# Another order of the key maxima, query projection and key projection in the opening stage of a fused attention and feed-forward kernel

## What was changed

The steps of FIRST get another order; the steps themselves, START, SCHEDULE and all functions are as before. MX 0 and MX 1 now stand ahead of QY 1. From there on the maxima stand in pairs between the other steps: before QY 3 stand 14 of the 26 instead of 7, and one pair, not a single one, follows each of K 0 to K 4 (up to MX 25). K 5 now stands behind MT, with K 6. As banks go by the place in the list, they are dealt out anew too.

```diff
 FIRST = [
     ("V", 0), ("SQ", 1), ("V", 1), ("RW", 1), ("QM", 1), ("V", 2), ("V", 3), ("TN", 1), ("CH", 0), ("RW", 2),
-    ("V", 4), ("QS", 0), ("QY", 1), ("MX", 0), ("TN", 2), ("MX", 1), ("RW", 3), ("MX", 2), ("QY", 2), ("MX", 3),
-    ("V", 5), ("MX", 4), ("TN", 3), ("MX", 5), ("V", 6), ("MX", 6), ("QY", 3), ("MX", 7), ("MX", 8), ("MX", 9),
-    ("MX", 10), ("MX", 11), ("MX", 12), ("K", 0), ("MX", 13), ("K", 1), ("MX", 14), ("K", 2), ("MX", 15), ("K", 3),
-    ("MX", 16), ("K", 4), ("MX", 17), ("K", 5), ("MX", 18), ("MX", 19), ("MX", 20), ("MX", 21), ("MX", 22),
-    ("MX", 23), ("MX", 24), ("MX", 25), ("MT", 0), ("K", 6),
+    ("V", 4), ("QS", 0), ("MX", 0), ("MX", 1), ("QY", 1), ("MX", 2), ("MX", 3), ("TN", 2), ("RW", 3), ("MX", 4),
+    ("MX", 5), ("V", 5), ("MX", 6), ("MX", 7), ("QY", 2), ("MX", 8), ("MX", 9), ("TN", 3), ("MX", 10), ("MX", 11),
+    ("V", 6), ("MX", 12), ("MX", 13), ("QY", 3), ("MX", 14), ("MX", 15), ("K", 0), ("MX", 16), ("MX", 17), ("K", 1),
+    ("MX", 18), ("MX", 19), ("K", 2), ("MX", 20), ("MX", 21), ("K", 3), ("MX", 22), ("MX", 23), ("K", 4), ("MX", 24),
+    ("MX", 25), ("MT", 0), ("K", 5), ("K", 6),
 ]
```

## What the kernel has to compute

```python
k = (key @ Wk.T + bk).reshape(b, lk, H, DH)      # key = value = ctx_1024, 32 x 1601 x 256
v = (value @ Wv.T + bv).reshape(b, lk, H, DH)
q = (query @ Wq.T + bq).reshape(b, lq, H, DH)    # query = layernorm(x), 32 x 64 x 256
score = jnp.einsum('bqhd,bkhd->bhqk', q, k) / jnp.sqrt(jnp.float32(DH))
score = score + jnp.where(valid, 0.0, NEG)[:, None, :, :]
attn = jax.nn.softmax(score, axis=-1)
ctx = jnp.einsum('bhqk,bkhd->bqhd', attn, v).reshape(b, lq, d)
```

## Where the time went without the edit

| | |
|---|---|
| median of 3 runs | 1548.21 us (1545.54 to 1550.07) |
| the profiled execution, its time | 1550.07 us |
| its span in the profile | 1548.3 us |
| busy in the span: PE, PEld, DVE, ACT, POOL | 90%, 64%, 68%, 58%, 49% |
| PE busy from 40 to 90 us, by 10 us | 7.13, 7.14, 9.79, 5.97, 7.35 us |
| granted TensorE clock there, share of full speed | 0.83, 1.00, 1.00, 0.78, 0.54 |
| PE busy from 100 to 180 us, by 20 us | 20.00 us each, clock 1.00 |

### Profiler output for the unedited kernel

The page is one execution under the profiler, slowest core; times in us unless marked ns, Lnnn a source line. Parts: engine busy times, 40 slices in busy tenths (PEclk is TensorE's granted clock), DMA queues, the critical chain, the costliest instruction groups (busy, mean ns, idle before and its releaser), DMA issues. The chain is left out here.

```text
span 1548.3 us, 55328 instructions
## 1 busy us (share of the span) xinstructions
PE 1392.4 (90%) x24379; PEld 993.4 (64%) x24379; DVE 1051.8 (68%) x1677; ACT 890.8 (58%) x1215; POOL 763.0 (49%) x545
## 2 busy tenths in 40 slices
PE   7799999999999999999999999999998677668508
PEld 4367777777777777777777777777776355434207
DVE  8646666666666666666666666666664868887994
ACT  6455665655655556656556655566565555545652
POOL 3555555555555555555555555555540588711000
PEclk9989999999999999999999999999999789879859
DMA  6644445445444444444454444444430521010001
GB/s 212 157 109 122 123 122 124 115 115 134 127 109 110 109 121 124 121 122 119 112 136 127 110 109 110 122 123 123 121 76 7 164 60 43 1 41 1 0 0 55
DMA packets 90510, 156.16 MB, mean 101 GB/s; under 512 B 16712, under 2 KB 55504, under 8 KB 90264
## 3 DMA queue, kind: packets, MB, share of 16 engines
q1 hardware_dynamic: 88544, 151.39, 37.5%
q10 hardware_dynamic: 1728, 1.25, 0.3%
HBM read 60.95 MB, written 2.20 MB: 41 GB/s over the span
## 5 line engine op out<-in xcount | busy, mean ns | idle before, releaser
L696 DVE TENSOR_REDUCE MXP<-W_PS 128x1 f32<-128x512 f32 x768 | 511.2, 689 | 339.4 <-PE W_PS L480 338.3
L573 ACT ACTIVATE PR<-S_PS 128x1024 f32<-128x1024 f32 (+1 forms) x416 | 409.2, 1030 | 144.8 <-PE S_PS L428 142.7
L375 POOL TENSOR_TENSOR K_HI<-K,MCOL 128x512 f16<-128x512 f32 (+1 forms) x210 | 200.8, 956 | 269.9 <-ACT K L581 269.9
L480 PE MATMUL W_PS<-STK,QS 105*128 105x512 f16 (+1 forms) x1024 | 280.1, 335 | 6.4 <-DVE MXP L696 2.7
L383 POOL TENSOR_TENSOR CTX_LO<-CTX,CTX_HI 128x3202 f16<-128x3202 f32 x31 | 187.9, 6061 | 195.8 <-DVE CTX_HI L674 186.4
L581 ACT ACTIVATE K<-W_PS,BK 128x512 f32<-128x512 f32 (+1 forms) x256 | 148.8, 595 | 170.2 <-PE W_PS L454 162.9
L428 PE MATMUL S_PS<-QS,STK 105*128 105x128 f16 (+1 forms) x3328 | 241.2, 221 | 3.8 <-ACT PR L573 2.5
L428 PEld LDWEIGHTS S_PS<-QS,STK 105*128 105x128 f16 (+1 forms) x3328 | 212.5, 100 | 47.9 <-ACT PR L573 3.5
L463 PE MATMUL W_PS<-WV_HI,CTX_HI 128*128 128x256 f16 (+1 forms) x832 | 228.4, 275 | 0.5 <-ACT V L616 0.2
L463 PE MATMUL W_PS<-WV_HI,CTX_LO 128*128 128x256 f16 (+1 forms) x832 | 227.9, 274 | 0.0
L463 PE MATMUL W_PS<-WV_LO,CTX_HI 128*128 128x256 f16 (+1 forms) x832 | 227.9, 274 | 0.0
(11 more groups left out here) (248 smaller groups left out, 1605.7 us busy)
## 6 DMA issues: line engine op xcount, KB each, us to landing
CTX<-in_ctx_t SPq DMA_DIRECT2D x64, 800.5 KB, 5.8
STK<-K_HI SPq DMA_DIRECT2D x256, 128.0 KB, 2.6
STK<-K_HI SPq DMA_DIRECT2D x256, 72.1 KB, 2.1
STK<-K_LO SPq DMA_DIRECT2D x128, 128.0 KB, 2.7
STK<-K_LO SPq DMA_DIRECT2D x128, 72.1 KB, 2.1
QSTK<-STK SPq DMA_DIRECT2D x12, 192.0 KB
SQS<-QK_HI SPq DMA_DIRECT2D x32, 64.0 KB, 2.2
X<-in_x SPq DMA_DIRECT2D x1, 1536.0 KB, 15.4
```

Source lines behind the costliest of these rows:

```text
L375: pool.tensor_tensor(K_HI[:, m, lo:hi], k32, zero, ALU.add).then_inc(k_hi, 1)
L480: last = pe.matmul(bank[:, s * LAST:s * LAST + hi - lo], QS[0:KROWS, w, j, :, :], STK[w][0:KROWS, j, lo:hi], start=True, stop=True, skip_g ...
L573: nc.scalar.activation(PR[0:m, (NT * b + i) % PR_RING, :], S_PS[par][0:m, :], ACT.Exp).then_inc(p_sb, 1)
L696: dve.tensor_reduce(MXP[:, j, at:at + 1], bank[:, :], AX.X, ALU.max).then_inc(mx_done, 1)
```

## Measured

| | before | after |
|---|---|---|
| median of 7 runs | 1548.21 us (1542.56 to 1550.07) | 1553.0 us (1550.72 to 1556.75) |
| profiled execution, its span | 1548.3 us | 1555.7 us |

A forecast was written before the change was run, and what follows sets the result against it. Chains, not a full engine, were taken to bound the opening; the query chain's 2.9 + 2 - 1.8, about +3.1 us, passes nearly one for one to the end, giving 1551.3 us, range 1547 to 1556.

The forecast's parts named there:

- the path: Opening: later query projections delay the copies into QSTK, the stack of batch 1 and the end, nearly one for one; about +3.1 us.
- the K steps: Opening, second chain: K 1 takes K 0's bank and waits for K_HI; period some 2.85 us instead of 1.52, hidden.
- the later stack: Stack of batch 1, begun at 75.40 us before: about 3.1 us later, hiding the delay of the first scores.
- 0.5 us for MT: End of the K chain: only two maxima stand between K 4 and MT, so MT comes only about 0.5 us later.
- 0.7 us for the first scores: Behind MT in the opening: the first scores come about 0.7 us later, hidden by the stack.
- The sum: Query projections in the opening: 2.9 + 2 - 1.8, about +3.1 us at the copies, the stack and the end.
- 2.9 us for QY 1 behind QS: Opening: MX 0 and MX 1 wait for QS ahead of QY 1, which starts at about 40.2 instead of 37.3 us.
- about 1 us each for the pairs of maxima: Opening: pairs of maxima, about 1.3 us on VectorE, between query steps add about 1 us each to QY 2 and QY 3.
- strongest way to a clear slowing: Opening: K-loop gaps and the QS wait drop the clock to 1.2 GHz; each K costs 1.3 us more, 1554 us or above.
- the credit of 1.8 us: QY 2 in the opening: maxima fill its 2.87 us idle gap, so without the lower clock it is some 1.8 us shorter.

## Afterwards

### Why the prediction was wrong

The prediction gave 1551.3 us, 3.1 us more than before, with a change within 0.3% as the likeliest outcome. The median of 7 was 1553.0 us, and over all executions the kernel is 0.53% slower, about 8 us. The direction of the shift and its path were right, its size was not.

**What was right: the path.** The main cause is that the three query projections in the opening are reached later, so that the copies of the queries into their stacked operand start later, and with them all that SyncE's queue has behind: the stacked keys of batch 1, for which TensorE stands still. In the first profile of the change the copies started at 69.03 us instead of 61.36, and the first maximum of the steady loop at 91.21 instead of 83.60; the wait ahead of it grew from 2.65 to 7.71 us. From the start of the copies to that maximum lie 22.2 to 22.3 us in six of the eight profiles, 22.8 and 22.65 in the two with products of zeros. With the query part of the list in the old order, and the K part changed, the kernel was back at the old time (0.9986, interval 0.9971 to 1.0001).

**What was right: the K steps cost nothing here.** The prediction had K 1 take the bank of K 0 and wait for ScalarE, a period of 2.85 us instead of 1.52, hidden behind the later stack. The period was 2.83 us. What it put too low was the delay at the end of this chain: 0.5 us for MT and 0.7 us for the first scores, where with the K part changed alone MT came at 77.57 us instead of 74.87 and the first scores 2.9 us later. The later stack hid that too. With single maxima between the K steps again, the first scores came 3.6 us earlier and the ratio stayed 1.0044; with the K part changed alone, TensorE still waited 1.90 us for the stack, but with some luck: its first scores and the products behind them ran at the full clock, 2.4 us of work where it was 4.5 before, and with 4.5 nothing of the wait would have been left, by this estimate.

**What was right, by its size: the order at the full clock.** The sum was 2.9 us for QY 1 behind QS, about 1 us each for the pairs of maxima on the way to QY 2 and to QY 3, less 1.8 us for a low clock of before that was to vanish. With TensorE fed with products of zeros in its waits, so that the clock stayed full, the steps took (us):

| | start of QY 1 | to QY 2 | to QY 3 | to the copies | copies start |
|---|---|---|---|---|---|
| before | 37.29 | 7.17 | 9.34 | 7.56 | 61.36 |
| the change, waits filled | 40.43 | 8.58 | 8.58 | 7.56 | 65.15 |
| the change, first profile | 40.61 | 11.01 | 8.76 | 8.65 | 69.03 |
| the change, second profile | 40.91 | 9.92 | 8.58 | 7.56 | 66.97 |

The row with the waits filled gives +3.14, +1.41 and -0.76 over before, together +3.79, where 2.9, 1 and 1 - 1.8 had been put. The first two were low by 0.2 and 0.4 us.

**The step that failed: the clock.** The prediction took the low clock of QY 2 away and let no other query step have one. Its strongest way to a clear slowing, 1554 us or above, named the wait for QS ahead of MX 0 as one reason for a falling clock, but put the cost on the K steps, not on the query step right behind that wait. In the first profile the copies started 7.67 us later and not 3.1: 3.32 us at the start of QY 1 (2.9 in the sum), 3.84 on the way to QY 2 (1 in the sum), -0.58 to QY 3 (-0.8), and 1.09 behind it (nothing). The wait for QS was 3.53 us, and QY 1 behind it took 5.23 us up to VectorE's copy, where with the wait filled it took 2.79: 2.4 us. In the first profile QY 3 lost 1.1 us more, behind a wait of 1.46 us for a bank; in the second it did not. The stall in front of QY 2 in the kernel before (2.87 us, with the low clock behind it) was the very sign for it: the same row that was used for the credit of 1.8 us priced the new stall as well. In the K steps, where the prediction had looked for it, the clock stayed full (1.00 from 70 to 80 us) with TensorE standing 0.9 us in every 2.8.

The Trainium skill says in TensorE: Matmul & The Clock Gate, Part 1, that the number of matmuls at the low clock differs from run to run of the same kernel. The two profiles of the unedited change agree: 5.23 and 4.14 us for QY 1, 3.89 and 2.79 for QY 3. The same page of the Trainium skill, in A second HAM failure mode, has short idle times between groups of matmuls around bank cycling that make the clock swing; the low clock in QY 3 behind a wait of only 1.46 us agrees with that, and the K steps, with 0.9 us of waiting in each, do not.

**QY 1 ahead of MX 0 again** recovered the most of all moves of one step: copies at 64.64 us, and a ratio of 1.0011 (1.0000 to 1.0022) against 1.0053 and 1.0035 for the whole change in its two measurements.

**What stays open** is the share of the clock in the median. In the profiles the low clock makes 1.8 to 3.9 us of the shift of the copies (66.97 or 69.03 less 65.15), but the kernel with filled waits took 1554.23 us in the median of 6 and the change 1553.72 in the median of 5 on the same chip. The clock elsewhere in the kernel is in the way: between the two profiles of the change, low clocks in the last batch and in the self-attention that were there or not go with 3.3 us. Two of the 5 executions of the change had a mean granted clock of 0.957 and 0.958, and none of the 6 with filled waits was above 0.954. That this hid the gain is likely and not shown. The 1.8 us credit may also be a wrong one for many executions. The low clock in QY 2 was there in both profiles with the old query part, but these are executions of 1550.07 and 1549.40 us, while runs of the two kernels go down to 1542.56 and 1543.44. Whether the shorter ones have no low clock in QY 2 was not profiled.

### What to carry to other kernels

Before moving a step of a chain, follow the chain to the queue at its end: here three projections decide when a queue of copies starts, and a wait of TensorE 20 us later passes every microsecond on to the end, while some 3 us more or less in the work between were free here, as long as they ended ahead of that wait. Put a step that already has its operands ahead of one that has to wait for them; MX 0 ahead of QY 1 left TensorE idle for 3.5 us, and by the rows of VectorE QY 1 had its operands for the last 2.4 of them. Where an edit makes TensorE wait some 3 us, price the next step at the lower clock as well, and look for a row of the kernel before that has done so already.

### What the runs showed of the hardware

The low clock behind a wait was not the same in two executions of one code: granted clock 0.72 and 0.83 of full speed from 40 to 50 us, after the same wait of 3.53 us. A wait of 1.46 us, with others shorter ahead of it, was followed by the low clock in three of the five profiles with the same order there and no products of zeros in that wait, while waits of 0.9 us in every 2.8 us left it full. And 30 products of zeros, 3.46 us, in a bank that nobody used there held it full through the next step. Low clocks far from the change also came and went between executions: the scores of the last batch took 1.07 us in one of eight profiles and 1.78 to 1.89 in the others. The time of the whole kernel goes with its mean granted clock. Of 31 executions of the kernel before on one chip, the six with a mean granted clock of 0.956 or more took 1542.7 to 1546.3 us, and the twenty with 0.951 or less took 1548.4 to 1552.6.
